# Filling a dense matrix from edges: one source one-hot per tile instead of per visit

**Trace summary.** How to read it: one execution, slowest core, us unless ns; L and a number is a source line. 1 busy time by engine, 2 the same in 40 slices (tenths; PEclk the granted TensorE clock), 3 DMA queues, 4 the chain that set the end, 5 groups by cost and what they waited for, 6 DMA issues and landing times. The chain is left out here.

```text
span 9083.8 us, 173711 instructions
## 1 busy us (share of the span) xinstructions
PE 7217.4 (79%) x30975; PEld 5470.9 (60%) x30976; DVE 6102.0 (67%) x11094; ACT 1221.2 (13%) x5089; POOL 5021.6 (55%) x5672
## 2 busy tenths in 40 slices
PE   0899969899999777775457888876788876688886
PEld 0899969888888444442135666653566654466664
DVE  1333346588885577771047889956889975788896
ACT  0222221100001000000011111120111111111111
POOL 0777730077763588881037766506767622776660
PEclk9999999899998899997669999978999996999997
DMA  9444446455553233337647777625777752677772
GB/s 43 104 119 122 120 109 187 135 153 154 154 153 90 64 110 110 110 110 275 266 112 194 208 202 200 190 63 166 205 205 205 204 141 86 187 212 201 201 202 70
DMA packets 1397364, 1394.65 MB, mean 154 GB/s; under 512 B 735957, under 2 KB 986574, under 8 KB 1396932
## 3 DMA queue, kind: packets, MB, share of 16 engines
q1 hardware_dynamic: 928212, 753.13, 29.4%
q0 software_dynamic: 163424, 409.43, 18.1%
q10 hardware_dynamic: 305424, 228.61, 8.1%
HBM read 1068.57 MB, written 322.01 MB: 153 GB/s over the span
## 5 line engine op out<-in xcount | busy, mean ns | idle before, releaser
L668 POOL DMA_INDIRECT gx<-table_g,gi x2352 | 2503.4, 1064 | 1092.5 <-issue 678.3
L1627 PE MATMUL ps<-work,ohT 128*128 128x273 f32 x5280 | 1457.4, 422 | 456.5 <-DVE work L1374 289.6
L1627 PEld LDWEIGHTS ps<-work,ohT 128*128 128x128 f32 x5280 | 1056.4, 204 | 983.3 <-issue 692.2
L1609 PE MATMUL ps<-rows,oh 128*128 x5280 | 1331.5, 397 | 148.9 <-issue 65.2
L1609 PEld LDWEIGHTS ps<-rows,oh 128*128 128x128 f32 x5280 | 1037.1, 200 | 436.2 <-issue 270.8
L2157 POOL TENSOR_SCALAR oh<-gx,lin 128x196 f32<-128x196 f32 x1176 | 887.8, 774 | 81.7 <-POOL lin L2153 81.1
L668 POOL DMA_INDIRECT gx<-table_r,gi x784 | 743.3, 948 | 307.0 <-issue 193.4
L1612 PE MATMUL ps<-gx,ident 128*128 x1320 | 711.9, 621 | 238.4 <-POOLq L645 237.1
L1882 PE MATMUL ps<-work,oh 128*128 128x272 f32 x3520 | 861.0, 398 | 40.1 <-issue 25.5
L668 POOL DMA_INDIRECT gx<-table_t,gi x784 | 741.4, 946 | 267.1 <-issue 215.0
L2168 PE MATMUL ps<-oh 128*128 128x196 f32 x2352 | 670.6, 367 | 220.8 <-DVE oh L2135 215.9
(11 more groups left out here) (333 smaller groups left out, 9186.9 us busy)
## 6 DMA issues: line engine op xcount, KB each, us to landing
oh<-hotT_d SPq DMA_DIRECT2D x660, 256.0 KB, 3.3
ohT<-hot_d SPq DMA_DIRECT2D x660, 256.0 KB
dense_d<-big SPq DMA_DIRECT2D x588, 98.0 KB
dense_d<-big ACTq DMA_DIRECT2D x588, 98.0 KB
hotT_d<-ohT SPq DMA_DIRECT2D x220, 256.0 KB
hot_d<-oh ACTq DMA_DIRECT2D x220, 256.0 KB, 2.0
oh<-hot_d SPq DMA_DIRECT2D x220, 256.0 KB, 2.7
ohT<-hotT_d SPq DMA_DIRECT2D x220, 256.0 KB
```

Of the source, the lines that this page charges most:

```text
L668: pool.indirect_dma_start(m.gx[:, u, k, 0:w], None, table, bass.IndirectOffsetOnAxis(m.gi[:, odd, u * K + k:u * K + k + 1].bitcast(U32), 0 ...
L1609: ins = nc.tensor.matmul(to[:, k * cols:(k + 1) * cols], m.oh[:, u, k, :], rows, start=not near or k == far, stop=not near)
L1627: ins = nc.tensor.matmul(sums(half), m.ohT[:, half, k * P:(k + 1) * P], rhs(half)[:, k, :], start=(k == 0), stop=(k == K - 1))
```

**Timings so far.**

| | us |
|---|---|
| median of three | 9070.87 |
| profiled execution | 9085.53 |
| its span | 9083.8 |
| the fill, 3054 to 4130 us of the span | 1076 |
| in the fill: TensorE busy | 857.37 |
| VectorE busy | 836.56 |
| ScalarE busy | 0.00 |
| GpSimd busy | 942.75 |

**Task.**

```python
def _L2_gnn_ref(emb, edge_weight, row, col, num_layers):
    w = edge_weight[:, None]
    X = emb
    for _ in range(num_layers):
        msgs = w * X[col]
        X = jax.ops.segment_sum(msgs, row, num_segments=n)
    return X
...
x = _layernorm(x + _L2_gnn_ref(x, edge_weight, src, dst, 3), axis=-1)
```

**Change tried.** GpSimd makes the plain one-hot of a tile once, in a ring of eight, and visits of that tile share it. For this the plan holds the high parts by tile (`t_hi`), the tile of each visit (`v_tile`) and, by tile, the count of visits after which it is finished (`t_done`). TensorE reads the tile number of a visit from a table into a register and addresses the one-hot with it. Of each four visits VectorE makes the weighted one-hots of numbers 0 and 2 in one operation, ScalarE those of 1 and 3 in three (square of the difference, 1 minus it cut at 0, times the weight). All stores are issued by SyncE. The product of constants stays.

```diff
@@ dense_plan, VectorE
-            nc.vector.tensor_copy(m.v_home[:, :], home)
+            step(nc.vector.tensor_scalar(last_i, dst_i[:, :, P - 1], WIN.bit_length() - 1, None, ALU.arith_shift_right))
+            step(nc.vector.tensor_copy(done_col, last_i))
+            step(nc.vector.tensor_scalar(done_col, done_col, float(NWIN - 1), 1.0, ALU.min, ALU.add))
+            nc.vector.tensor_tensor(done_col, done_col, tile_col, ALU.add).then_inc(s("dones"), 1)
...
+            step(nc.vector.tensor_copy(m.v_home[:, :], home))
+            nc.vector.tensor_scalar(m.v_tile[:, :], tile_of[0:1, :], float(TC * TP - 1), None, ALU.min)
@@ dense_plan, TensorE
-            for k in range(2):
-                ins = pick(hi_t, k, bank(6 + k))
...
-            pick(hi_t, 2, bank(0))
+            for c in range(TC):
+                ins = nc.tensor.transpose(turned((6, 7), c), hi_t[:, c, :], m.ident[0:TP, 0:TP])
...
+            for c in range(TC):
+                ins = nc.tensor.matmul(turned((2, 4), c)[0:1, :], done_col[:, c:c + 1], m.ident[0:TP, 0:TP], start=True, stop=True)
@@ dense_fill, VectorE
-                need(dve, s("made"), v - RING + 1)
-                nc.vector.tensor_scalar(spots[:, u, :], m.iota_row[:, :], m.v_key[:, bass.ds(v, 1)],
-                                        m.v_w[:, bass.ds(v, 1)], ALU.is_equal, ALU.mult).then_inc(s("hot"), 1)
+                if u in by_dve:
+                    need(dve, s("made"), v - RING + 1)
+                    nc.vector.tensor_scalar(spots[:, u, :], m.iota_row[:, :], m.v_key[:, bass.ds(v, 1)],
+                                            m.v_w[:, bass.ds(v, 1)], ALU.is_equal, ALU.mult).then_inc(s("hot_dve"), 1)
@@ dense_fill, ScalarE
+                need(act, s("made"), v - RING + 1)
+                nc.scalar.activation(apart[:, u, :], m.iota_row[:, :], ACT.Square, bias=m.v_key[:, bass.ds(v, 1)],
+                                     scale=-1.0).then_inc(s("apart"), 1)
+                act.wait_ge(s("apart"), n + 1)
+                nc.scalar.activation(there[:, u, :], apart[:, u, :], ACT.Relu, bias=m.ones[:, 0:1], scale=-1.0
+                                     ).then_inc(s("there"), 1)
+                act.wait_ge(s("there"), n + 1)
+                nc.scalar.activation(spots[:, u, :], there[:, u, :], ACT.Copy, scale=m.v_w[:, bass.ds(v, 1)]
+                                     ).then_inc(s("hot_act"), 1)
@@ dense_fill, GpSimd: turns of four tiles, not of four visits
+                nc.gpsimd.tensor_copy(numbers, m.t_hi[:, bass.ds(t, RING)]).then_inc(s("numbers"), 1)
+                later = not isinstance(i, int) or i > 1
+                if later:
+                    _, done = nc.values_load_multi_w_load_instructions(
+                        m.t_done[0:1, bass.ds(t - AHEAD, RING)], engines=(mybir.EngineType.Pool,), min_val=1, max_val=VISITS)
+                pool.wait_ge(s("numbers"), i + 1)
+                for u in range(RING):
+                    if later:
+                        pool.wait_ge(s("made"), done[u])
+                    pool.sem_inc(s("place"), 1)
+                    nc.gpsimd.tensor_scalar(his[:, odd * RING + u, :], m.hi_no[:, :], numbers[:, u:u + 1], None,
+                                            ALU.is_equal).then_inc(s("high"), 1)
@@ dense_fill, TensorE
-                pe.wait_ge(s("hot"), v + 1)
-                pe.wait_ge(s("high"), v + 1)
+                tile = pe.value_load(m.v_tile[0:1, bass.ds(v, 1)], min_val=0, max_val=tiles - 1)
+                if u in by_dve:
+                    pe.wait_ge(s("hot_dve"), len(by_dve) * i + by_dve.index(u) + 1)
+                else:
+                    pe.wait_ge(s("hot_act"), len(by_act) * i + by_act.index(u) + 1)
+                pe.wait_ge(s("high"), tile + 1)
                 need(pe, s("summed"), v - RING + 1)
-                nc.tensor.matmul(m.ps[:, u, 0:HIS], spots[:, u, :], his[:, u, :], start=True, stop=True
-                                 ).then_inc(s("made"), 1)
+                nc.tensor.matmul(m.ps[:, u, 0:HIS], spots[:, u, :],
+                                 his[:, bass.ds(tile & (AHEAD - 1), 1), :].rearrange("p a h -> p (a h)"),
+                                 start=True, stop=True).then_inc(s("made"), 1)
                 nc.tensor.matmul(m.ps[:, RING + u, :], m.ident_b[:, :], filler, start=True, stop=True)
@@ dense_fill, stores
-        def store(eng, slots):
-            def body(i, u):
-                if u not in slots:
-                    return
...
         @block.sync
         def _(sp):
-            store(sp, (0, 2))
-
-        @block.scalar
-        def _(act):
-            store(act, (1, 3))
+            def body(i, u):
+                v = i * RING + u
+                home = sp.value_load(m.v_home[0:1, bass.ds(v, 1)], min_val=0, max_val=NWIN + RING - 1)
+                sp.wait_ge(s("summed"), v + 1)
+                sp.dma_start(m.dense_d.rearrange("(w p) h -> w p h", p=P)[bass.ds(home, 1)].rearrange("a p h -> (a p) h"),
+                             sums[:, u, :]).then_inc(s(f"stored{u}"), 16)
+            groups(sp, body, turns)
```

More of the change, by code:

```diff
@@ L168, in allocate @@
     at = DENSE_AT + 4 * VISITS
-    m.v_key, m.v_hi, m.v_w, m.win_no = (m.big[:, at + n * VISITS:at + (n + 1) * VISITS] for n in range(4))
+    m.v_key, m.v_w, m.win_no = (m.big[:, at + n * VISITS:at + (n + 1) * VISITS] for n in (0, 2, 3))
+    m.t_hi = m.big[:, at + VISITS:at + VISITS + TC * TP]
     m.gx_all = sb("gx", [P, RING * K * TAB3])
@@ L174, in allocate @@
     m.v_home = m.gx_all[0:1, VISITS:2 * VISITS].bitcast(I32)
+    m.v_tile = m.gx_all[0:1, 0:VISITS].bitcast(I32)
+    at = 3 * VISITS + HIS
+    m.t_done = m.gx_all[0:1, at:at + TC * TP].bitcast(I32)
     m.gi = sb("gi", [P, 2, RING * K], I32)
@@ L1983, in dense_plan @@
     tile_col = m.rows[0:TP, 5 * VISITS + 8:5 * VISITS + 8 + TC]
+    at = 5 * VISITS + 16
+    last_i = m.rows[0:TP, at:at + TC].bitcast(I32)
+    done_col = m.rows[0:TP, at + TC:at + 2 * TC]
     spill, home = m.XT[0:1, 0:VISITS], m.gx[0:1, 0, :, :].rearrange("p k w -> p (k w)")[:, 0:VISITS]
@@ L1990, in bank, with turned @@
         return m.ps[:, n, 0:VISITS // 3]
+    def turned(banks, c):
+        return m.ps[:, banks[c // 4], c % 4 * TP:(c % 4 + 1) * TP]
     with ExitStack() as ctx:
@@ L2059, in _ @@
                                                in1=bank(3 + k), op0=ALU.mult, op1=ALU.add).then_inc(s("v_keys"), 1)
+            dve.wait_ge(s("picked"), 4)
+            for c in range(TC):
+                nc.vector.tensor_copy(m.t_done[:, c * TP:(c + 1) * TP], turned((2, 4), c)[0:1, :])
         @block.scalar
@@ L2063, in _ @@
             act.wait_ge(s("picked"), 2)
-            for k in range(2):
-                nc.scalar.copy(m.v_hi[:, third(k)], bank(6 + k))
-            act.wait_ge(s("picked"), 3)
-            nc.scalar.copy(m.v_hi[:, third(2)], bank(0))
+            for h in range(2):
+                lo, hi = (0, 4) if not h else (4, TC)
+                nc.scalar.copy(m.t_hi[:, lo * TP:hi * TP], m.ps[:, 6 + h, 0:(hi - lo) * TP]).then_inc(s("copied"), 1)
+            act.wait_ge(s("picked"), 4)
             for k in range(3):
-                nc.scalar.copy(m.v_w[:, third(k)], bank((1, 2, 3)[k])).then_inc(s("copied"), 1)
+                nc.scalar.copy(m.v_w[:, third(k)], bank((0, 1, 3)[k])).then_inc(s("copied"), 1)
         @block.tensor
@@ L2093, in _ @@
             ins.then_inc(s("picked"), 1)
+            for c in range(TC):
+                ins = nc.tensor.transpose(turned((6, 7), c), hi_t[:, c, :], m.ident[0:TP, 0:TP])
+            ins.then_inc(s("picked"), 1)
+            pe.wait_ge(s("edge_weight"), 16)
             for k in range(2):
-                ins = pick(hi_t, k, bank(6 + k))
+                ins = pick(w_t, k, bank(k))
             ins.then_inc(s("picked"), 1)
-            pick(hi_t, 2, bank(0))
[L2098 to L2102, removed]
-def dense_fill(nc, m):
-    spots = m.one_hots[:, 0:RING * P].rearrange("p (n q) -> p n q", n=RING)
-    at = RING * P
-    his = m.one_hots[:, at:at + RING * HIS].rearrange("p (n h) -> p n h", n=RING)
+            pe.wait_ge(s("dones"), 1)
+            pe.wait_ge(s("v_keys"), 3)
+            pick(w_t, 2, bank(3))
+            for c in range(TC):
+                ins = nc.tensor.matmul(turned((2, 4), c)[0:1, :], done_col[:, c:c + 1], m.ident[0:TP, 0:TP], start=True, stop=True)
+            ins.then_inc(s("picked"), 1)
+def dense_fill(nc, m):
+    AHEAD = 2 * RING
+    tiles = TC * TP
+    spots = m.ohT[:, 0, :].rearrange("p (n q) -> p n q", n=RING)
+    apart = m.ohT[:, 1, :].rearrange("p (n q) -> p n q", n=RING)
+    there = m.work[:, 0, 0:RING * P].rearrange("p (n q) -> p n q", n=RING)
+    his = m.one_hots[:, 0:AHEAD * HIS].rearrange("p (n h) -> p n h", n=AHEAD)
     sums = m.big[:, 0:RING * HIS].rearrange("p (n h) -> p n h", n=RING)
+    turns = VISITS // RING
     filler = m.iota_b[:, :].unsqueeze(1).to_broadcast([P, K, P])
-    turns = VISITS // RING
+    by_dve = (0, 2)
```

(25 more changed lines are left out.)

**Predicted.** The prediction took SyncE's store steps to bound the fill at 1.2 us per visit, about 1,420 us against 1,076 (+344); with -5 for the preparation, 9,071 + 344 - 5 = 9,410 us, range 9,290 to 9,520.

**After the run.** Change in run time: +5.9%.

The changed kernel takes 9619.42 us (median of four, 9600.84 to 9621.0) against 9073.06 us for the kernel before: a ratio of 1.0589, 95% interval 1.0572 to 1.0606. The forecast was 9,410 us, 9,290 to 9,520; the direction was right, the loss of 546 us is 1.6 times the 339 us forecast.

The account below looks back on a forecast made before the run.

Parts of the forecast that it names:

- One queue holds the stage at the length of a store's steps: Fill, SyncE issuing all stores: its sequencer steps limit each visit to 1.2 us, against 0.6 us with two queues.
- 1.2 us per store, 1,176 x 1.2 = 1,411 us: Fill: one store round read as 1.2 us without waiting, times 1,176 visits; with loop ends about 1,420 us, against 1,076.
- TensorE needs perhaps 1 us in all and stays just below: Fill, TensorE's sequencer: a 302 ns load with arithmetic before each product, perhaps 1 us, just below SyncE's 1.2 us.
- GpSimd and VectorE lose work: Fill: a third of GpSimd's one-hots and half of VectorE's go; those alone would allow about 0.75 to 0.8 us per visit.
- ScalarE's six operations fit: Fill: ScalarE's six short operations per four visits fit easily; no time added.
- The preparation loses 5 us: Preparation before the fill: loses 21 selection products of about 0.5 us and gains small ones, -5 us.

**Why the direction was right and the size wrong.**

**The main cause, which the runs show.** The fill, in which the dense matrix is built, grew from 1,076 to 1,626 us. It makes 1,176 visits, and before the change GpSimd set their pace at 0.915 us each. The change gives two sequencers more to do per visit than that. SyncE, with all stores on it, goes through a table load, arithmetic, a check and an issue without ever waiting, 1.38 us a visit with its share of the loop end. TensorE's sequencer, which now loads the tile number and works out an address in front of each product, needs 1.34 us a visit for its steps. Each alone is enough: moving all stores to SyncE and changing nothing else took the kernel from 9,077.5 to 9,626.9 us; sharing the one-hots, with two store queues and all weighted one-hots on VectorE as before, took it to 9,598.4 us, though in this form TensorE's loop has 38 steps a turn of four visits and not 36. With both table loads gone, and SyncE still issuing every store and ScalarE still making half of the weighted one-hots, it took 9,071.2 us, a ratio of 0.9991 (0.9978 to 1.0004).

**"One queue holds the stage at the length of a store's steps": right.** The forecast found this in the trace before, by following one store from its address to the step before its wait and from the end of the wait to the end of the issue. The profile's page could not show it, since it counts SyncE as idle. The Trainium skill says in "Trainium Kernel Development and Optimization", section Key Constraints, that issuing transfers from several engines only saves the sequencer's issue time; this case's traces agree: with one queue and both table loads gone, the fill moved 110 GB/s, as with two queues before. In the changed kernel the issue with the steps around it was the limit, and the transfers fell to 73 GB/s.

**"1.2 us per store, 1,176 x 1.2 = 1,411 us": mis-sized, it measured 1.38 us and 1,626.** This is the step of the forecast that failed, and the path was right: two pieces of the sum are missing. The one round that was read is as short as the shortest of the changed kernel's, and it was rounded down: from 3601.73 us, where the first step after the wait begins, to 3602.98, where the next wait could end, it took 1.24 us (its last step ends at 3602.95, not 3602.93). In the changed kernel the rounds inside a turn measure 1.25, 1.29 and 1.34 us, 1.29 on average. And the loop end was put at about 10 us for the whole fill. It measures 0.36 us per turn of four visits: 1.65 us instead of 1.29 from issue to issue. A kernel in which SyncE's loop held eight visits bears this out as far as it can: it took 9,556.6 us, 63 us less than the changed kernel, and its fill was 47 us shorter, 0.32 us for each loop end saved, with TensorE setting the pace by then. For 294 turns, 4 x 0.09 + 0.36 = 0.72 us a turn make 212 us, which is the distance of 1,411 from the 1,626 us measured, to 3 us. The Trainium skill, in "Advanced Engine Details and Errata", section Control Flow Timing, puts a compare-and-branch at about 108 ns. In this trace SyncE's next step starts 252 ns after the start of the branch, and the counter's step and a longer first load (340 ns in the median against 272 to 278 for the others) come on top. For the cost of the loop end the measurement decides.

**"TensorE needs perhaps 1 us in all and stays just below": mis-sized, it measured 1.34 us.** The 1 us was not added up from rows. With SyncE's table load left out of the changed kernel, which takes SyncE far from the limit, the kernel fell only to 9,554.9 us and the fill to 1,577 us, and TensorE's sequencer shows no wait in it. So repairing the queue alone, which the forecast's reading suggests, gives back 65 us of 546. The load itself was read rightly at 302 ns; what was missed are the steps around it, each 18 to 151 ns long and about 60 ns after the last one: the check, the sum for each wait, the masking of the tile number, the address. They together take about three times as long as the load. The Trainium skill, in "DMA: Bandwidth & Descriptors", section Latency and other measured facts, gives a floor of about 600 ns for such a load. The record of the load alone is half of that here, 302 ns in the median, and the measurement decides; from the load's start to the end of the check behind it, it is 0.59 us.

**"GpSimd and VectorE lose work": right, and off the path.** GpSimd was busy 639 us instead of 943, VectorE 693 instead of 837. Both waited for TensorE's products instead. Nothing of this gain can appear while a visit costs a sequencer more than 0.915 us, so the forecast's 0.75 to 0.8 us per visit for the arithmetic alone stays untested: no run kept the shared one-hots and took the table load off TensorE.

**"ScalarE's six operations fit": right.** 401 ns each, 708 us in all, and with both table loads gone they cost nothing.

**"The preparation loses 5 us": too small.** From its first to its last instruction it took 86 us before and 74 after, 12 us less. Against the 550 us of the fill this is little.

**The clock is not the cause.** The granted clock in the fill fell from 1.00 to 0.80 as TensorE's busy share fell from 80% to 73%. In the kernel without SyncE's table load, a turn of four visits at 2.4 GHz took 5.33 us and one at 1.2 GHz 5.44 us, so the half clock costs at most 0.03 us a visit; in the changed kernel it costs nothing that shows.

**How SyncE holds TensorE back.** It isn't through the buffers. In the changed kernel each of VectorE's 1,176 sums starts within 0.37 us of the product's end, so none waits for a store, and TensorE's weight load starts 0.05 us after its sequencer's last step each time, so TensorE waits for nobody either. What grows is TensorE's table load, 362 ns in the median against 302 in the kernel without SyncE's. From 3060 to 4560 us of the changed kernel, the 272 of these loads that start 0.48 to 0.51 us after the start of the latest store issue take 297 to 304 ns. The 813 that start 0.75 to 0.84 us after it take 328 to 414 ns, and all of them end 1.15 to 1.19 us after that start. SyncE's own load behind a loop end does the same: it starts 0.81 us after the issue and ends at 1.14 to 1.17. So a load that comes at the wrong moment after a store's issue is held until that moment has passed, and this stretches TensorE's turn from 5.36 to SyncE's 5.53 us. With stores alone on one queue, where TensorE loads nothing, the buffers do it: VectorE's sums waited 560 us for stores to land.

**What stays open.** What keeps the load from ending in that stretch after an issue, the traces don't say.

**What to carry to other kernels.**

Count the sequencer steps of each engine per pass of a loop as one more engine with a pace of its own: gaps included, loop end included, averaged over a whole turn and not read from one round. A table lookup that saves 0.77 us of arithmetic on one engine, in one pass of three, is no gain if it brings another engine's sequencer to 1.34 us of steps in every pass, 0.6 of them for load, arithmetic and check. When a profile shows long idle time released by "issue", or every engine waiting for one that is itself not busy, look at the register and issue steps before anything else.

**What the runs showed of the hardware.**

A register loaded from a table costs a sequencer 0.28 us (SyncE) to 0.30 us (TensorE) for the load and, with the arithmetic and the check behind it, 0.53 to 0.59 us, and in all these rounds the sequencer starts no other step in that time. A loop end costs SyncE 0.36 us beyond a usual round, though its recorded steps add up to 0.15. A load of TensorE's that starts 0.75 to 0.84 us after the start of a store's issue ends only 1.15 to 1.19 us after it (813 loads of the changed kernel); one that starts 0.48 to 0.51 us after it takes its usual 0.30 us. Two sequencers with entirely different work came out about 3% apart, 5.53 and 5.36 us a turn: taking SyncE's table load away gave back 65 of 546 us, and the kernel with all stores on SyncE and no table load on TensorE kept the whole loss (9,626.9 us).
